# Moving the layer norms' Newton rounds from VectorE to GpSimd and their scaling to ScalarE, in a two-layer decoder

## The chip, the cores and the metric

The kernel runs on one core of a Trainium2 chip. The metric is the device time of one execution in microseconds (us); lower is better. TensorE does the matmuls, VectorE (DVE), ScalarE (ACT) and GpSimd (POOL) work on tiles of 128 partitions, and SyncE starts the transfers. Each engine runs its own instruction stream in order, and the streams meet at semaphores.

## The reference, cut to what matters

Eight sequences of 256 tokens of width 128 go through two decoder layers. Six sublayers follow one another, each with a residual and a layer norm without gain or offset:

```
def _layernorm(x, axis=-1, eps=1e-05):
    m = jnp.mean(x, axis=axis, keepdims=True)
    v = jnp.var(x, axis=axis, keepdims=True)
    return (x - m) / jnp.sqrt(v + eps)

x = _layernorm(x + _L0_attn_ref(x, ...))      # 16 heads of 8, causal, rotary
x = _layernorm(x + _L0_xattn_ref(x, ctx_768)) # 1 head of 128 over 1601 context rows
x = _layernorm(x + _L0_ffn_ref(x, ...))       # 32 experts, 8 chosen, and a shared one
x = _layernorm(x + _L1_attn_ref(x, ...))      # 16 heads of 8, causal, relative positions
x = _layernorm(x + _L1_xattn_ref(x, ctx_768)) # 12 heads of 64 over 1601 context rows, masked
x = _layernorm(x + _L1_ffn_ref(x, ...))       # 2 of 8 experts are used
```

So there are 6 norms for each of 8 sequences, 48 in all, and each must be complete before its sublayer's successor starts.

## The kernel before, in words

Every engine has a generator for each sublayer, cut into pieces by `yield`. `weave` runs two lists of pieces together, always the same on every engine: the "stream", which is the 12-head cross attention of one sequence, and the "fronts", which are the five smaller sublayers of the next sequences. While one sequence is in its cross attention, the next one goes through the fronts. For sequence b the order of the fronts is: sublayer 0 (self attention), 1 (context attention), then the last feed-forward of sequence b-2, then 2 (experts), 3 (second self attention). The order is fixed when the program is built; `WEIGHT` says how much of the stream goes between two pieces of a front.

A stream step (`cross_steps`, one of 84 in a sequence) is, on TensorE, one or two matmuls for a row maximum (`part_max`, L872), six for scores (L901 to L903), and six for values (L916 to L918) of the step but one before. ScalarE takes the exponential of a step's scores (`exps`, L1220), GpSimd subtracts its rounded half (`sub`, L1336, tile `xp_l`), and VectorE reduces the maxima (`reduce_part`, L1685). TensorE's values of step n wait for GpSimd's subtraction of step n; its next maxima wait for VectorE's reduction of earlier ones, since they share banks of PSUM.

A norm takes the last `NORM` = 6 pieces of its sublayer, called N0 to N5 below. TensorE, ScalarE and GpSimd have nothing to do in them, so only stream steps run there: about five of them lie between N0 and the piece behind N5. VectorE's `normalise` fills them: N0 the statistics (L1505, L1510), N1 the variance plus epsilon and a first estimate of its inverse root by the shift of the number's bits (L1515, L1518, L1520), N2 to N4 one Newton round each (L1524, L1526, L1528), and N5 the scaling of both 128x128 tiles of x (L1535, tiles `xsf`, `xsx`, `xst`, `ys`). Every instruction of the chain waits for the one before it through a semaphore (`step`, `settle`). Right behind N5 TensorE transposes the result (`transposes`, L642), ScalarE copies the transpose (`stream`, L1133, tile `xt_f`) and the next sublayer begins. A norm is named by n: 1 and 4 end the self attentions, 2 the context attention, 3 the experts, 5 the cross attention (its pieces lie in stream steps 5 to 10 of the next sequence), 6 the last feed-forward, whose result goes to the output.

Of the kernel before, what the change touches and what calls it, by code (L numbers as in the profile page):

```python
# [43 lines left out]
P = 128  # L44
# [94 lines left out]
STEPS = (114, 123, 328, 50, 41)  # L139
# [22 lines left out]
def decoder_kernel(nc, d, out, dve_steps):  # L162

    ctx = ExitStack()
    with ctx:
# [125 lines left out]
        carrier = sb("carrier", [P, 1])  # L291

# [111 lines left out]
        xs_ready = [count(f"xs_ready{n}") for n in range(7)]  # L404

# [720 lines left out]
        def _(act):  # L1126
# [7 lines left out]

            def self_attention(b, i):
# [43 lines left out]
                for _ in range(1 + QUOTIENTS + NORM):  # L1179
                    yield  # L1180

# [50 lines left out]
            def context_attention(b):  # L1232

                stream(b, 1)
                context_high(b)
                yield
                query(b, 0, 0)
                yield
                for piece in range(5):
                    if piece == TOKENS_AT:  # L1240
                        tokens_high(b)
                    yield
                row(b, 0, 0)
# [6 lines left out]
                for _ in range(1 + NORM):  # L1250
                    yield
# [14 lines left out]
            def cross_steps(b, h_from, h_to):  # L1266

                for h in range(h_from, h_to):
                    for p in range(NPAIR):
                        bn, hn = b.next_head(h + 1)  # L1270
                        if p == 6 and bn is not None:
                            row(bn, 1, hn)
                            b3, h3 = b.next_head(h + 3)
                            if b3 is not None:
                                query(b3, 1, h3)
                        exps(b, 1, h, p)
                        if p == 1 and h > 0:
                            sums(b, 1, h - 1)
                        elif p == 1 and not b.known(0):
                            sums(b.plus(-1), 1, XH - 1)  # L1280
                        if h == CUT and p == 4 and not b.known(NB - 1):
                            stream(b.plus(1), 4)
                        yield

            def cross_end(b):
# [3 lines left out]
                for _ in range(1 + NORM):  # L1289
                    yield  # L1290

            def experts(b):
# [19 lines left out]
                for _ in range(NORM):  # L1312
                    yield

            def last_ffn(b):
# [6 lines left out]
                for _ in range(NORM):  # L1322
                    yield
# [11 lines left out]
        def _(pool):  # L1335
            sub = lambda out, a, b_: nc.gpsimd.tensor_tensor(out, a, b_, ALU.subtract)  # L1336

            def idle(n):
                for _ in range(PIECES[n]):
                    yield  # L1340

            def attention_low(b, i):
# [10 lines left out]
                for _ in range(after):  # L1353
                    yield

            def context_attention(b):
# [23 lines left out]
                for _ in range(2 + NORM):  # L1380
                    yield

            def cross_steps(b, h_from, h_to):

                for n in range(h_from * NPAIR, h_to * NPAIR):
# [3 lines left out]
                    sub(xp_l[0:k_, n % 3, 0:w], xp_slot(1, n)[0:k_, 0:w], xp_high(n, k_, 0, w)).then_inc(xa_l[1].sem, 1)  # L1389
                    yield  # L1390

            run(pool, lambda n, b: [lambda: attention_low(b, 0), lambda: context_attention(b), lambda: idle(2), lambda: attention_low(b, 1),
                                 lambda: cross_steps(b, 0, CUT), lambda: idle(5), lambda: cross_steps(b, CUT, XH), lambda: idle(7),
                                 lambda: idle(8), lambda: idle(9)][n]())


        @block.vector
        def _(dve):
# [13 lines left out]
            v.memset(trib[:], 0.0).then_inc(dve_self, 1)  # L1412
            dve.wait_ge(dve_self, 9)
# [87 lines left out]
            def normalise(b, n, side, res):  # L1501

                st6, mv, nr, nri, xs = side.st6, side.mv, side.nr, side.nri, source[n]
                for t in range(QT):
                    m = v.bn_stats(st6[:, t, :], res[:, t, :])  # L1505
# [3 lines left out]
                for t in range(QT):  # L1509
                    m = v.bn_aggr(mv[:, t, :], st6[:, t, :])  # L1510
                step(m)
                settle()
                yield
                var, y, q = nr[:, 0, :], nri[:].bitcast(F32), nr[:, 1, :]
# [7 lines left out]
                yield  # L1522
                for _ in range(3):
                    step(stt(q, y, -0.5, y, ALU.mult, ALU.mult))  # L1524
                    settle()
                    step(tt(q, q, var, ALU.mult))  # L1526
                    settle()
                    step(stt(y, q, 1.5, y, ALU.add, ALU.mult))  # L1528
                    settle()
                    yield  # L1530
                if n == 6:

                    dve.wait_ge(x_out.sem, b.n * 16 + 16)
                for t in range(QT):
                    m = ts(xs[:, t, :], res[:, t, :], mv[:, t, 0:1], y[:, t:t + 1], ALU.subtract, ALU.mult)  # L1535
                m.then_inc(xs_ready[n].sem, 1)
                yield
# [531 lines left out]
```

## Time and profile before

| | |
|---|---|
| median of 3 runs | 2263.66 us (2257.88 to 2267.17) |
| the profiled execution | 2256.6 us, span of the profile 2254.6 us |
| TensorE | 1949.8 us busy, 86% of the span |
| VectorE | 1416.5 us, 63% |
| GpSimd | 971.9 us, 43% |
| ScalarE | 817.8 us, 36% |
| mean granted TensorE clock | 0.934 of full |

The span runs from the first to the last instruction; the device time has 2.0 us around it. From the third sequence on the work repeats from sequence to sequence with a period of about 269 us, so one period can be read for all.

### The profile page before, as it was taken

How to read it: one execution, taken by the hardware profiler on the slowest of the kernel's cores; microseconds unless marked ns; L12 is line 12 of the kernel's file. 1: busy time of each engine (PE TensorE's matmuls, PEld its weight loads, DVE VectorE, ACT ScalarE, POOL GpSimd, SP SyncE). 2: the span in 40 equal slices, each digit the busy share in tenths (PEclk: the TensorE clock that was granted, in tenths of full speed). 3: DMA queues.
4: the chain of work that ended last, by engine and by line, in shares of the span. 5: the costliest groups of instructions: out<-in, count | busy, mean ns of one | idle time of the engine just before them, and what ended most of it. 6: DMA issues, size and time to landing. Idle time of an engine off the chain costs nothing.

```text
span 2254.6 us, 40952 instructions
## 1 busy us (share of the span) xinstructions
PE 1949.8 (86%) x14696; PEld 1498.9 (66%) x14696; DVE 1416.5 (63%) x3800; ACT 817.8 (36%) x1665; POOL 971.9 (43%) x988
## 2 busy tenths in 40 slices
PE   5686889898888889888898888989889898989997
PEld 3453568667766677566686676766767666767886
DVE  5555667656775577755766557764677656775554
ACT  2222333334333434324343343333433334433442
POOL 2202443455335553336434463344533555335554
PEclk7677899999999999899999999999999999999998
DMA  5000000000000000000000000000000000000000
GB/s 166 25 0 1 14 13 1 1 2 25 3 1 1 4 26 1 1 3 15 15 1 1 1 25 4 1 2 2 25 4 1 1 1 1 4 1 1 1 3 4
DMA packets 24110, 22.68 MB, mean 10 GB/s; under 512 B 16266, under 2 KB 22132, under 8 KB 23412
## 3 DMA queue, kind: packets, MB, share of 16 engines
q1 hardware_dynamic: 23892, 19.89, 3.2%
q8 instruction: 123, 2.02, 0.4%
q14 instruction: 95, 0.78, 0.1%
HBM read 18.83 MB, written 1.05 MB: 9 GB/s over the span
## 4 chain that ended last, share of the span: by engine, by line
PE 50%; DVE 22%; issue 17%; POOL 7%; ACT 3%; DVEq 0%; POOLq 0%; ACTq 0%
POOL xp_l L1336 4%; PE ps L901 4%; PE ps L916 4%; PE ps L917 3%; PE ps L918 3%; PE ps L903 3%; PE ps L902 3%; POOL pr_l L1336 3%; PE ps L872 3%; PE ps L1062 3%; DVE xmax_x L1685 3%; PE ps L1049 2%; PE ps L1050 2%; DVE smax L1603 2%; PE ps L867 1%
## 5 line engine op out<-in xcount | busy, mean ns | idle before, releaser
L1336 POOL TENSOR_TENSOR xp_l<-xp 128x512 f16<-128x512 f32 (+1 forms) x672 | 670.9, 999 | 1030.5 <-ACT xp L1220 1029.9
L1220 ACT ACTIVATE xp<-ps 128x512 f32<-128x512 f32 (+1 forms) x672 | 379.4, 565 | 711.0 <-PE ps L903 710.5
L1685 DVE TENSOR_REDUCE xmax_x<-ps 128x1 f32<-128x512 f32 x576 | 394.8, 688 | 277.4 <-PE ps L872 257.2
L1336 POOL TENSOR_TENSOR pr_l<-pr 128x512 f16<-128x512 f32 (+1 forms) x248 | 250.6, 1031 | 215.4 <-ACT pr L1176 197.3
L916 PE MATMUL ps<-xp,cx_tok 128*97 128x256 bf16 (+1 forms) x624 | 177.1, 284 | 7.8 <-ACT xo_x L1230 7.6
L916 PE MATMUL ps<-xp,c_tok 128*97 128x256 bf16 (+1 forms) x624 | 177.1, 284 | 7.4 <-ACT xo_x L1230 7.4
L917 PE MATMUL ps<-xp,c_tok 128*97 128x256 bf16 (+1 forms) x624 | 175.7, 282 | 0.0
L917 PE MATMUL ps<-xp,cx_tok 128*97 128x256 bf16 (+1 forms) x624 | 175.5, 281 | 0.0
L901 PE MATMUL ps<-xq_h,cx_hl 99*128 99x256 f16 (+1 forms) x624 | 175.5, 281 | 0.0
L901 PE MATMUL ps<-xq_h,c_hl 99*128 99x256 f16 (+1 forms) x624 | 175.4, 281 | 0.0
L903 PE MATMUL ps<-xq_h,cx_hl 96*128 96x256 f16 (+1 forms) x624 | 175.3, 281 | 0.0
L903 PE MATMUL ps<-xq_h,c_hl 96*128 96x256 f16 (+1 forms) x624 | 175.0, 281 | 0.0
L902 PE MATMUL ps<-xq_l,cx_hl 99*128 99x256 f16 (+1 forms) x624 | 173.8, 279 | 0.0
L902 PE MATMUL ps<-xq_l,c_hl 99*128 99x256 f16 (+1 forms) x624 | 173.6, 278 | 0.0
L918 PE MATMUL ps<-xp_l,cx_tok 128*97 128x256 f16 (+1 forms) x624 | 173.1, 277 | 0.0
L918 PE MATMUL ps<-xp_l,c_tok 128*97 128x256 f16 (+1 forms) x624 | 173.0, 277 | 0.0
L1603 DVE TENSOR_REDUCE smax<-ps 128x2 f32<-128x512 f32 (+1 forms) x192 | 123.8, 687 | 43.8 <-PE ps L722 41.1
L1176 ACT ACTIVATE pr<-ps 128x512 f32<-128x512 f32 x192 | 104.2, 594 | 107.9 <-PE ps L759 107.8
L872 PE MATMUL ps<-c_hl,xq_h 99*128 99x512 f16 x288 | 114.3, 400 | 22.9 <-DVE xmax_x L1685 22.1
L872 PE MATMUL ps<-cx_hl,xq_h 99*128 99x512 f16 x288 | 113.0, 392 | 18.6 <-DVE xmax_x L1685 18.6
L772 PE MATMUL ps<-pr,vm 128*128 128x128 bf16 (+1 forms) x512 | 119.0, 253 | 5.3 <-POOL pr_l L1336 2.7
L773 PE MATMUL ps<-pr,vm 128*128 128x128 bf16 (+1 forms) x512 | 117.6, 250 | 0.0
(330 smaller groups left out, 4224.2 us busy)
## 6 DMA issues: line engine op xcount, KB each, us to landing
ct<-in_ctxT SPq DMA_DIRECT2D x8, 600.4 KB
raw_tok<-in_ctx SPq DMA_DIRECT2D x8, 576.0 KB
c_wg<-in_wg SPq DMA_DIRECT2D x1, 1088.0 KB, 7.8
c_wu<-in_wu SPq DMA_DIRECT2D x1, 1088.0 KB, 9.9
c_wd<-in_wd SPq DMA_DIRECT2D x1, 1088.0 KB, 5.0
xin<-in_x SPq DMA_DIRECT2D x8, 128.0 KB, 2.1
out<-ys SPq DMA_DIRECT2D x8, 128.0 KB, 1.9
c_wd<-in_sel SPq DMA_DIRECT2D x1, 768.0 KB
```

The costliest lines, as they stand in the source:

```text
L772: mm(o, value_of(v_h, kt, h), high, start=(g == 0 and k == 0), stop=False, skip_group_check=True)
L872: mm(bank(PART_BANK[q], P, 0, n), xq_h[:, h, t * P:(t + 1) * P], contexts[b.odd].h[:, k0:k0 + n], start=True, stop=True).then_inc(xa_x[1]. ...
L901: mm(o, c.h[:, cols], xq_h[:, h, :], start=(j == 0), stop=False, skip_group_check=True)
L902: mm(o, c.h[:, cols], xq_l[:, h, :], start=False, stop=False, skip_group_check=True)
L903: m = mm(o, c.l[:, cols], xq_h[0:DC, h, :], start=False, stop=True, skip_group_check=True)
L916: mm(o, c.tok_h[0:k_, kt, :], xp_high(n, k_, j * SEQ, SEQ), start=(kt == 0), stop=False, skip_group_check=True)
L917: mm(o, c.tok_l[0:k_, kt, :], xp_high(n, k_, j * SEQ, SEQ), start=False, stop=False, skip_group_check=True)
L918: m = mm(o, c.tok_h[0:k_, kt, :], xp_l[0:k_, n % 3, j * SEQ:(j + 1) * SEQ], start=False, stop=(kt == NK - 1), skip_group_check=True)
L1220: fn(xp_slot(i, n)[0:k_, 0:w], bank(first_bank + n % 2, k_, 0, w), ACT.Exp, scale=scale).then_inc(xa_e[i].sem, 1)
L1336: sub = lambda out, a, b_: nc.gpsimd.tensor_tensor(out, a, b_, ALU.subtract)
L1603: red(smax[:, t, heads[0]:heads[-1] + 1:LANES], tiles(bank((6, 7, 5)[g % 3]), (t + 1) * P), AX.X, ALU.max).then_inc(sa_xd[i].sem, 1)
L1685: red(cross.xmax[:, t, c:c + 1], bank(PART_BANK[q], P, 0, PARTS[c][1]), AX.X, ALU.max).then_inc(xa_xd[1].sem, 1)
```

## The change: the rounds on GpSimd, the scaling on ScalarE

VectorE's `normalise` keeps the statistics and adds three instructions: variance plus epsilon, the first estimate in one operation (the bits times -0.5 plus a constant, in place of a shift and a subtraction), and the variance times -0.5. All of it stands in N0; the last one tells GpSimd through the semaphore `nv`. GpSimd's `rounds` makes the three Newton rounds of four operations each in N1, N2 and N3, and in N3 two more, for minus the mean times the root: 14 operations on 128x2 numbers, each waiting for the one before through `nw`. ScalarE's `normalise` waits in N5 for the fourteenth and scales both tiles with scale and bias from two small tiles. The pieces keep their places in the weave, and TensorE's program is the same.

```
@@ scalar @@
+            def normalise(b, n, side, res):
+                for _ in range(NORM - 1):
+                    yield
+                if n == 6:
+                    act.wait_ge(x_out.sem, b.n * 16 + 16)
+                act.wait_ge(nw[n].sem, nw[n].at(b, 14))
+                y = side.nri[:].bitcast(F32)
+                for t in range(QT):
+                    m = fn(source[n][:, t, :], res[:, t, :], ACT.Identity, bias=side.nr[:, 1, t:t + 1], scale=y[:, t:t + 1])
+                m.then_inc(xs_ready[n].sem, 1)
+                yield
@@ gpsimd @@
+            def rounds(b, n, side):
+                done = 0
+                def then(m):
+                    m.then_inc(nw[n].sem, 1)
+                    nonlocal done
+                    done += 1
+                    if done < 14:
+                        pool.wait_ge(nw[n].sem, nw[n].at(b, done))
+                var, y, q = side.nr[:, 0, :], side.nri[:].bitcast(F32), side.nr[:, 1, :]
+                g = nc.gpsimd
+                yield
+                pool.wait_ge(nv[n].sem, nv[n].at(b, 1))
+                for last in (False, False, True):
+                    then(g.tensor_tensor(q, y, y, ALU.mult))
+                    then(g.tensor_tensor(q, q, var, ALU.mult))
+                    then(g.tensor_tensor(q, q, fixed[:, 0, :], ALU.add))
+                    then(g.tensor_tensor(y, y, q, ALU.mult))
+                    if last:
+                        then(g.tensor_tensor(q, side.mv[:, :, 0], y, ALU.mult))
+                        then(g.tensor_tensor(q, q, fixed[:, 1, :], ALU.mult))
+                    yield
+                yield
+                yield
@@ gpsimd, cross_steps (ScalarE's has the same two lines, behind exps) @@
+                norm = None if b.known(0) else rounds(b.plus(-1), 5, cross)
                 for n in range(h_from * NPAIR, h_to * NPAIR):
                     ...
                     sub(xp_l[0:k_, n % 3, 0:w], ...).then_inc(xa_l[1].sem, 1)
+                    if not b.known(0) and 5 <= n < 5 + NORM:
+                        next(norm)
                     yield
@@ vector, normalise @@
                 for t in range(QT):
-                    m = v.bn_stats(st6[:, t, :], res[:, t, :])
+                    m = v.bn_stats(side.st6[:, t, :], res[:, t, :])
                 ...
-                yield
-                step(ts(var, mv[:, :, 1], EPS, None, ALU.add))
-                settle()
-                step(ts(nri[:], nr[:, 0, :].bitcast(I32), 1, None, ALU.logical_shift_right))
-                settle()
-                step(ts(nri[:], nri[:], -1.0, float(0x5F3759DF), ALU.mult, ALU.add))
-                settle()
-                yield
-                for _ in range(3):
-                    step(stt(q, y, -0.5, y, ALU.mult, ALU.mult))
-                    settle()
-                    step(tt(q, q, var, ALU.mult))
-                    settle()
-                    step(stt(y, q, 1.5, y, ALU.add, ALU.mult))
-                    settle()
-                    yield
-                if n == 6:
-                    dve.wait_ge(x_out.sem, b.n * 16 + 16)
-                for t in range(QT):
-                    m = ts(xs[:, t, :], res[:, t, :], mv[:, t, 0:1], y[:, t:t + 1], ALU.subtract, ALU.mult)
-                m.then_inc(xs_ready[n].sem, 1)
-                yield
+                step(ts(side.nr[:, 0, :], side.mv[:, :, 1], EPS, None, ALU.add))
+                settle()
+                step(ts(side.nri[:], side.nr[:, 0, :].bitcast(I32), -0.5, float(0x5F3759DF), ALU.mult, ALU.add))
+                settle()
+                ts(side.nr[:, 0, :], side.nr[:, 0, :], -0.5, None, ALU.mult).then_inc(nv[n].sem, 1)
+                for _ in range(NORM):
+                    yield
```

## Rows read from the trace of the kernel before

**Rows 1.** The page: the span, and each engine's busy time.

```profile
span 2254.6 us, 40952 instructions
PE 1949.8 (86%) x14696; PEld 1498.9 (66%) x14696; DVE 1416.5 (63%) x3800; ACT 817.8 (36%) x1665; POOL 971.9 (43%) x988
```

**Rows 2.** TensorE's waits in one period (1043.75 to 1312.58 us): total, times, longest.

```profile
PE ps L872 <- DVE xmax_x L1685: 6.2, 9, 1.6
PE ps L867 <- DVE xmax_x L1685: 3.8, 3, 2.2
```

**Rows 3.** Busy time of each engine in two stretches with norms, and in that whole period.

```profile
1097.00:1107.00 10.00, 8.46 (x69) 7.06 (x69) 8.94 (x32) 3.63 (x7) 5.54 (x6) 1.00 0.01 2
1174.50:1186.00 11.50, 9.38 (x74) 7.25 (x73) 9.96 (x26) 4.20 (x10) 5.82 (x6) 1.00 0.00 1
sum 268.83, PE 237.44 PEld 184.42 DVE 175.94 ACT 101.92 POOL 121.49; mean PE 26.38 PEld 20.49 DVE 19.55 ACT 11.32 POOL 13.50
```

**Rows 4.** VectorE's timeline at the end of norm 6 (start us, duration us).

```profile
1105.01 0.70 DVE L1524 SCALAR_TENSOR_TENSOR nr_f<-nri_f 128x2 f32<-128x2 f32 x1
...
1106.24 1.35 DVE L1535 TENSOR_SCALAR ys<-res_f,mv_f,nri_f 128x128 f32<-128x128 f32 x2
1107.51 0.68 DVE L1685 TENSOR_REDUCE xmax_x<-ps 128x1 f32<-128x512 f32 x1
```

**Rows 5.** TensorE's timeline: waits beside norm 6 and beside norm 4.

```profile
1108.24 0.39 PE L872 MATMUL ps<-cx_hl,xq_h 99*128 99x512 f16 x1 [1.56 <-DVE xmax_x L1685]
1251.34 0.68 PE L867 MATMUL ps<-xt_x,a_mat 128*99 128x256 f32 x2 [2.21 <-DVE xmax_x L1685]
```

**Rows 6.** Norm 3 of that period, from the timelines of all four engines.

```profile
1175.99 0.15 DVE L1510 BATCH_NORM_AGGREGATE mv_f<-st_f 128x2 f32<-128x6 f32 x1
1176.52 0.37 ACT L1220 ACTIVATE xp<-ps 65x256 f32<-65x256 f32 x1
1176.97 0.61 POOL L1336 TENSOR_TENSOR xp_l<-xp 65x256 f16<-65x256 f32 x1 [1.24 <-ACT xp L1220]
1178.78 1.04 POOL L1336 TENSOR_TENSOR xp_l<-xp 128x512 f16<-128x512 f32 x1 [1.20 <-ACT xp L1220]
1180.33 1.04 POOL L1336 TENSOR_TENSOR xp_l<-xp 128x512 f16<-128x512 f32 x1 [0.51 <-ACT xp L1220]
1182.26 0.39 PE L872 MATMUL ps<-cx_hl,xq_h 99*128 99x512 f16 x1 [0.75 <-DVE xmax_x L1685]
1185.20 0.44 PE L642 MATMUL ps<-c_ident,xsf 128*128 128x128 f32 x2 [1.21 <-DVE xsf L1535]
```

**Rows 7.** The second-last norm of the run, with no stream beside it.

```profile
2237.11 0.49 DVE L1505 BATCH_NORM_STATS2 st_x<-res_x 128x6 f32<-128x128 f32 x2
2237.74 0.15 DVE L1510 BATCH_NORM_AGGREGATE mv_x<-st_x 128x2 f32<-128x6 f32 x1
2237.92 0.17 DVE L1515 TENSOR_SCALAR nr_x<-mv_x 128x2 f32<-128x2 f32 x1
2238.12 0.17 DVE L1518 TENSOR_SCALAR nri_x<-nr_x 128x2 int32<-128x2 int32 x1
...
2240.30 0.60 DVE L1535 TENSOR_SCALAR xst<-res_x,mv_x,nri_x 128x128 f32<-128x128 f32 x2
2240.95 0.69 PE L642 MATMUL ps<-c_ident,xst 128*128 128x128 f32 x2 [4.73 <-DVE xst L1535]
```

**Rows 8.** TensorE's waits for norms between 50 and 225 us, in the first sequence.

```profile
PE ps L642 <- DVE xsf L1535: 9.9, 3, 4.3
```

**Rows 9.** GpSimd's subtraction by shape: count, busy us, mean ns.

```profile
L1336 POOL TENSOR_TENSOR pr_l<-pr 128x512 f16<-128x512 f32 x240 | 246.0, 1045 | 215.4 <-ACT pr L1176 197.3 <-ACT pr L1220 17.8
L1336 POOL TENSOR_TENSOR pr_l<-pr 65x256 f16<-65x256 f32 x8 | 4.9, 611 | 0.0
```

**Rows 10.** ScalarE's groups: a copy, and an activation with a pointer for its bias.

```profile
L1133 ACT COPY xt_f<-ps 128x256 f32<-128x256 f32 x40 | 15.0, 374 | 78.4 <-PE ps L642 78.4
L1149 ACT ACTIVATE qk_h<-ps,w1b 128x256 f16<-128x256 f32 x16 | 7.3, 475 | 9.7 <-PE ps L660 9.7
```

More of the change, by code:

```diff
@@ L138 @@
 PART_BANK = [4, 0, 0, 4, 0, 4]
-STEPS = (114, 123, 328, 50, 41)
+STEPS = (74, 83, 208, 30, 21)
 SLOT = 32
@@ L291, in decoder_kernel @@
         carrier = sb("carrier", [P, 1])
+        fixed = sb("fixed", [P, 2, QT])
         qk_h = sb("qk_h", [P, 2, SEQ], F16)
@@ L404, in decoder_kernel @@
         xs_ready = [count(f"xs_ready{n}") for n in range(7)]
+        nv = [count(f"nv{n}") for n in range(7)]
+        nw = [count(f"nw{n}", 14) for n in range(7)]
         def both(name, per):
@@ L1178, in self_attention @@
                         yield
-                for _ in range(1 + QUOTIENTS + NORM):
+                for _ in range(1 + QUOTIENTS):
                     yield
+                yield from normalise(b, 3 * i + 1, front, front.res[0])
             def context_high(b):
@@ L1249, in context_attention @@
                 yield
-                for _ in range(1 + NORM):
-                    yield
+                yield
+                yield from normalise(b, 2, front, front.res[0])
             def cross_start(b):
@@ L1266, in cross_steps @@
             def cross_steps(b, h_from, h_to):
+                norm = None if b.known(0) else normalise(b.plus(-1), 5, cross, cross.res[b.plus(-1).odd])
                 for h in range(h_from, h_to):
@@ L1276, in cross_steps @@
                         exps(b, 1, h, p)
+                        if not b.known(0) and 5 <= NPAIR * h + p < 5 + NORM:
+                            next(norm)
                         if p == 1 and h > 0:
@@ L1288, in cross_end @@
                 yield
-                for _ in range(1 + NORM):
-                    yield
+                yield
+                yield from normalise(b, 5, cross, cross.res[b.odd])
             def experts(b):
@@ L1311, in experts @@
                 yield
-                for _ in range(NORM):
-                    yield
+                yield from normalise(b, 3, front, front.res[0])
             def last_ffn(b):
@@ L1321, in last_ffn @@
                     yield
-                for _ in range(NORM):
-                    yield
+                yield from normalise(b, 6, front, front.res[0])
             def folding(_):
@@ L1338, in idle @@
             def idle(n):
-                for _ in range(PIECES[n]):
+                for _ in range(n):
                     yield
+            def rounds(b, n, side):
[20 more added lines that the diff above has]
+                yield
+                yield
             def attention_low(b, i):
@@ L1352, in attention_low @@
                         yield
-                for _ in range(after):
+                for _ in range(1 + QUOTIENTS):
                     yield
+                yield from rounds(b, 3 * i + 1, front)
             def context_attention(b):
@@ L1379, in context_attention @@
                     yield
-                for _ in range(2 + NORM):
-                    yield
+                yield
+                yield
+                yield from rounds(b, 2, front)
             def cross_steps(b, h_from, h_to):
+                norm = None if b.known(0) else rounds(b.plus(-1), 5, cross)
                 for n in range(h_from * NPAIR, h_to * NPAIR):
@@ L1389, in cross_steps @@
                     sub(xp_l[0:k_, n % 3, 0:w], xp_slot(1, n)[0:k_, 0:w], xp_high(n, k_, 0, w)).then_inc(xa_l[1].sem, 1)
+                    if not b.known(0) and 5 <= n < 5 + NORM:
+                        next(norm)
                     yield
-            run(pool, lambda n, b: [lambda: attention_low(b, 0), lambda: context_attention(b), lambda: idle(2), lambda: attention_low(b, 1),
-                                 lambda: cross_steps(b, 0, CUT), lambda: idle(5), lambda: cross_steps(b, CUT, XH), lambda: idle(7),
-                                 lambda: idle(8), lambda: idle(9)][n]())
+            run(pool, lambda n, b: [lambda: attention_low(b, 0), lambda: context_attention(b), lambda: chain(idle(PIECES[2] - NORM), rounds(b, 3, front)), lambda: attention_low(b, 1),
+                                 lambda: cross_steps(b, 0, CUT), lambda: chain(idle(PIECES[5] - NORM), rounds(b, 6, front)), lambda: cross_steps(b, CUT, XH), lambda: idle(PIECES[7]),
+                                 lambda: idle(PIECES[8]), lambda: chain(idle(PIECES[9] - NORM), rounds(b, 5, cross))][n]())
         @block.vector
@@ L1412, in _ @@
             v.memset(trib[:], 0.0).then_inc(dve_self, 1)
+            v.memset(fixed[:, 0, :], 1.5)
+            v.memset(fixed[:, 1, :], -1.0)
             dve.wait_ge(dve_self, 9)
```

7 lines of the change are left out of this document (1 added, 6 removed).

## The prediction

> **What bounds the kernel now.** I read the page first [rows 1]: TensorE is busy for 86% of the span, VectorE for 63%, GpSimd for 43%, ScalarE for 36%. No engine but TensorE is near full, so the time is TensorE's work plus its waits. The list of TensorE's waits over one period [rows 2] shows for what: VectorE's row maxima, twelve waits with 10.0 us together, ahead of everything else. The busy time by stretches [rows 3] shows where VectorE is short: over the period of 268.8 us it is busy for 176 us, but beside the norms it is busy for 8.94 us of 10 and for 9.96 of 11.5 (the sum counts overlapping instructions double, so this is full). VectorE's timeline says how a norm holds TensorE up [rows 4, 5]: the reduction that frees the bank of the next maxima starts at 1107.51, behind the scaling of norm 6 (1106.24, 1.35 us) and a Newton round, and TensorE, which came to it at 1106.69, waits 1.56 us. Beside norm 4 the same takes 2.21 us. Beside norm 3 there are 0.75 us for a reduction and 1.21 us for the scaled tile itself [rows 6]. Adding such waits over the five norm stretches of a period (TensorE's timeline, nine waits, from 0.3 to 2.2 us) gives 8.6 us. That is the most that a relief of VectorE by norms can give back, 3.2% of a period.
>
> Where no stream runs, a norm lies wholly on the path [rows 7, 8]: from the first statistics at 2237.11 to the end of the scaling at 2240.90 it takes 3.79 us, and TensorE waits 4.73 us. This is so for the four norms of the first sequence and the last two of the run.
>
> **What leaves VectorE.** The three rounds are nine instructions, one every 0.20 us (in [rows 7] L1515 and L1518 start 0.20 us apart, and so do the others), so 1.8 us; the scaling is 0.60 us; the shift and subtraction become one instruction, while the factor -0.5 is new, so that is nothing. Undisturbed this is 2.4 us for each norm. Beside GpSimd's subtraction it is more: the first instruction of a round took 0.70 us and the scaling 1.35 us in place of 0.16 and 0.60 [rows 4], and norms in the stream have 4 to 6.4 us of their own. The 528 instructions removed thus take about 150 us off VectorE's 1416 us, but only the 8.6 us a period above are TensorE's waits.
>
> The page SBUF — State Buffer of the Trainium skill (section Who interferes with whom) says that a VectorE instruction with two SBUF inputs, or in a two-port mode, is held for the whole of a GpSimd instruction that reads SBUF, and the reverse. The durations in [rows 4] agree. By that rule the new GpSimd instructions can hold VectorE too, but each only for its own short duration.
>
> **What GpSimd gets.** No row of before shows a 128x2 operation on GpSimd. The same subtraction takes 1045 ns for 512 elements a partition and 611 for 256 [rows 9]; the straight line through both meets zero elements at 611 - (1045 - 611) = 177 ns. To that comes the release, since each operation waits for the one before: ScalarE's exponential ends at 1176.89 and GpSimd starts at 1176.97 [rows 6], 0.08 us. I take 0.18 + 0.08 = 0.26 us an operation, 3.64 us for fourteen. Bounds: if a wait of GpSimd for itself is as quick as one of VectorE for itself (0.04 us between instructions in [rows 7]), 0.22 us; from the other side, twice VectorE's whole step of 0.20 us, 0.40 us. GpSimd has room on average (121 of 269 us a period [rows 3]), and six norms add 6 x 3.64 = 22 us. In the stretch it has not: about five subtractions of 1.04 us and 3.64 us lie in 8 to 10 us, and a subtraction behind a round waits for it.
>
> **What ScalarE gets.** Two activations of 128x128 with two pointers. A copy of 128x256 takes 374 ns, one with a pointer 475 [rows 10]; half the width with a pointer is some 0.35 us, and I take 0.65 us for both. ScalarE has room, but it stands in order: until GpSimd's fourteenth operation is done, the exponentials and the copy of the transpose behind it wait. The bounds are 0.5 and 0.9 us.
>
> **The walk through norm 3** [rows 6]. VectorE's last statistics end at 1176.14; three instructions at 0.20 us release GpSimd at 1176.8. It is in a subtraction until 1177.58, makes round one until 1178.62, the subtraction of 1178.78 until 1179.82, then rounds two and three with no stream between (ten operations) until 1182.42. The subtraction that ran at 1180.33 now ends at 1183.46. TensorE needs that one for the values ahead of the transposes; it would have been there at about 1182.7 without its wait of 0.75 us, and so waits until 1183.5, as late as it was before. The scaled tile is ready at 1182.5 + 0.65 = 1183.2, so the transposes start behind the values at 1184.1 in place of 1185.20: 1.1 us gained. The same walk, with the pieces' order in `weave`, gives: norm 1, 0.8 us gained (a wait of 0.88 us for a reduction goes, and GpSimd is in time); norm 4, 0.3 gained, since the wait of 2.21 us goes but ScalarE then waits for GpSimd until about 1253.3 and the next copy with it; norm 6, 0.4 gained, for the wait of 1.56 us goes and is nearly replaced by one for a late subtraction; norms 2 and 5, which overlap, 0.4 lost, as the copy L1133 for the last feed-forward stands behind the scaling of norm 2. The sum is 2.2 us a period. Six periods give 13.2 us, and the second sequence, which has norms 1, 3 and 4 beside a stream, some 1.5: 14.7 us.
>
> **The exposed norms.** In [rows 7] the last statistics end 0.78 us after the start; the three instructions bring it to 1.38, GpSimd to 1.38 + 3.64 + 0.08 = 5.10, ScalarE to 5.75. Against 3.79 that is 1.96 us more, for six norms 11.8 us.
>
> **The sum.** 11.8 - 14.7 = -2.9 us on the profiled 2256.6 us, 2253.7 us. The median of the runs, 2263.66 us, lies 7.1 us above that execution, so I forecast 2260.8 us, rounded 2261. Half a per cent, 11 us, is about what a measurement of this kernel can tell from no change.
>
> How it hangs on GpSimd's step: at 0.22 us the walks give 3.6 us a period, and the exposed norms cost 1.4 us each: -25 + 8 = -17 us. At 0.30 a period loses 0.3 us, and with 2.4 us each: +2 + 14 = +16 us. At 0.35, where late subtractions and the late scaling stop TensorE in every norm but 3, a period loses 3.7 us: +26 + 19 = +45 us.
>
> **Rivals.** (1) Faster: GpSimd's step is 0.22 us or less, or the relief reaches more than my walks count. For it speaks that VectorE is full in just these stretches; the limit is all 8.6 us a period, -52 + 8 = -44 us, or 2220 us; the case centres on 2240. Against it, the rounds stand in GpSimd's queue ahead of subtractions that TensorE needs. (2) Slower: GpSimd's dependent step is long, 0.35 us, and the rounds become what the stretch waits for: 2309 us. It decides from 0.29 us on, where the sum passes +11 us. For it speaks that GpSimd's time for nothing is a line's end, not a row, and that fourteen steps stand in a chain. Against it speaks the slope that holds for both shapes. The GPSIMD Engine Reference of the Trainium skill (section Engine selection) says that for elementwise work of two inputs GpSimd is about half as fast as VectorE, and that VectorE should have it. Read as a rule on a whole step, it would make each 0.40 us; the same step, taken above from VectorE's row alone, would end near 2330 us. (3) The change does nothing, as the removed work was hidden: this ends within the forecast's band, and the waits in [rows 5] speak against it.
>
> **Chances.** The forecast's case (step 0.24 to 0.28 us) 0.35, the faster rival 0.32, the slower one 0.33. So faster by over 0.5% 0.32, within 0.5% 0.35, slower 0.33. The range for eight in ten reaches into both rivals: from 2235 (the faster one short of its limit) to 2308 (the slower one's 0.35 us). The likeliest case's own range is 2250 to 2272.
>
> **What would show it.** Right: GpSimd's 128x2 groups at 0.16 to 0.20 us, starts 0.26 us apart; VectorE's busy time near 1265 us; the waits for L1685 beside norms 4 and 6 gone; in their place small waits for `xp_l` or for `xt_f`; the exposed norms 5.7 us long, TensorE's last wait for a norm near 6.7 us. Wrong: starts 0.35 us apart or more, TensorE's values waiting for L1336 by the tens of us, or ScalarE standing before its scaling for 3 us and more in each norm.

## The result and the profile after

The changed kernel takes 2276.05 us (median of ten runs, 2266.22 to 2279.89), the kernel before beside it 2256.56 us (ten runs, 2242.4 to 2267.17). The ratio of the two kernels' runs is 1.0074, with a 95% interval from 1.0058 to 1.0091: slower by 0.74%, some 17 us (the medians alone lie 19.5 us apart). The range of the prediction holds the time. The forecast of no change, 2261 us, was wrong, and its sum of -2.9 us has the wrong sign. The 7.1 us that the forecast put on top came from a median of three runs; over ten runs of the kernel before that median is 2256.56 us, so they were no part of the change.

The page of the changed kernel, span and busy time, answers to [rows 1]. Its profiled execution took 2278.66 us, and its mean granted TensorE clock is 0.926 of full where before it was 0.934.

```profile
span 2276.9 us, 40980 instructions
PE 1963.1 (86%) x14696; PEld 1507.8 (66%) x14696; DVE 1276.4 (56%) x3274; ACT 853.4 (37%) x1761; POOL 1095.1 (48%) x1660
```

VectorE lost 140 us of work, as intended, and GpSimd gained 123 us. TensorE has the same 14696 matmuls, yet 13 us more busy time; its idle time, the span less the busy time, grew by 9 us (304.8 to 313.8). So part of the loss isn't in a wait, but in matmuls that run slower.

TensorE's waits over the whole run (total us, times, longest). Of this view and of those below only the rows that the text reads are shown.

```profile
PE ps L919 <- POOL xp_l L1354: 25.5, 24, 1.9
PE ps L875 <- DVE xmax_x L1718: 20.8, 32, 1.6
...
PE ps L1115 <- ACT xt_f L1136: 16.0, 7, 2.6
...
PE ps L870 <- DVE xmax_x L1718: 10.2, 10, 2.8
```

The same view of the kernel before:

```profile
PE ps L872 <- DVE xmax_x L1685: 40.6, 58, 1.6
...
PE ps L867 <- DVE xmax_x L1685: 28.5, 24, 2.8
...
PE ps L1112 <- ACT xt_f L1133: 3.9, 7, 0.6
```

Line by line: the waits for maxima that the change was to remove fell from 69.1 to 31.0 us (L872 and L867 before, L875 and L870 after). Two new ones stand against that: 25.5 us for GpSimd's late subtractions, which had no row in this view of before, and 16.0 us for the copy of the transpose that the last feed-forward needs, where it was 3.9 us.

What one norm does is seen at norm 2, together with the copy of norm 5's transpose for the last feed-forward. In the kernel before, this place lies at 1088 to 1095 us, ahead of the first stretch of [rows 3], which holds norm 6:

```profile
1092.09 0.38 PE L642 MATMUL ps<-c_ident,xst 128*128 128x128 f32 x2
1092.50 0.37 ACT L1133 COPY xt_f<-ps 128x256 f32<-128x256 f32 x1 [0.29 <-PE ps L642]
1093.02 0.36 PE L1112 MATMUL ps<-c_f_gate,xt_f 128*128 128x8 f32 x2 [0.56 <-ACT xt_f L1133]
1093.24 0.68 PE L1113 MATMUL ps<-f_m,xt_f 128*128 128x256 f32 x2
...
1094.62 0.60 DVE L1535 TENSOR_SCALAR xsf<-res_f,mv_f,nri_f 128x128 f32<-128x128 f32 x2
```

The copy comes right behind the transposes (`xst` is norm 5's result, `xsf` here norm 2's), and the scaling of norm 2 on VectorE comes later without touching it. The same place of the changed kernel:

```profile
1100.30 0.86 ACT L1147 ACTIVATE xst<-res_x,nr_x,nri_x 128x128 f32<-128x128 f32 x2
1100.48 0.20 POOL L1376 TENSOR_TENSOR nr_f<-nri_f 128x2 f32<-128x2 f32 x1 [0.51 <-DVE nr_f L1568]
...
1101.65 1.04 POOL L1354 TENSOR_TENSOR xp_l<-xp 128x512 f16<-128x512 f32 x1 [0.16 <-POOL nri_f L1379]
...
1103.68 0.38 PE L645 MATMUL ps<-c_ident,xst 128*128 128x128 f32 x2
...
1105.12 0.20 POOL L1382 TENSOR_TENSOR nr_f<-nr_f,fixed 128x2 f32<-128x2 f32 x1
1105.35 0.88 ACT L1147 ACTIVATE xsf<-res_f,nr_f,nri_f 128x128 f32<-128x128 f32 x2 [1.55 <-POOL nr_f L1382]
1106.13 0.35 ACT L1136 COPY xt_f<-ps 128x256 f32<-128x256 f32 x1
1106.63 0.36 PE L1115 MATMUL ps<-c_f_gate,xt_f 128*128 128x8 f32 x2 [2.57 <-ACT xt_f L1136]
1106.84 1.16 PE L1116 MATMUL ps<-f_m,xt_f 128*128 128x256 f32 x2
```

Read it from the end. TensorE waits 2.57 us for the copy L1136. The transposes that this copy reads began at 1103.68 and were done by about 1104.1. ScalarE could have copied then, but the scaling of norm 2 stands ahead of the copy in its queue, and that waits for GpSimd's fourteenth operation, which ends at 1105.32. The copy has nothing to do with norm 2; it belongs to the cross attention's result of the sequence two before. The rounds' starts lie 0.27 us apart (1100.48 and, in the row behind it, 1100.75), and the pair of activations takes 0.88 us.

TensorE then runs slowly. The pair of L1116 at 1106.84 takes 1.16 us, where the pair of L1113 took 0.68. Over the whole run, by shape (count, busy us, mean ns, idle before), the kernel before and then the changed one:

```profile
L1113 PE MATMUL ps<-f_m,xt_f 128*128 128x256 f32 x32 | 11.7, 456 | 0.0
L1112 PE MATMUL ps<-c_f_gate,xt_f 128*128 128x8 f32 x32 | 5.4, 242 | 3.9 <-ACT xt_f L1133 3.9
```

```profile
L1116 PE MATMUL ps<-f_m,xt_f 128*128 128x256 f32 x32 | 16.9, 628 | 0.0
L1115 PE MATMUL ps<-c_f_gate,xt_f 128*128 128x8 f32 x32 | 6.4, 273 | 16.0 <-ACT xt_f L1136 16.0
```

Busy time by stretches of the changed kernel has the clock that was granted (the column behind POOL): 1.00 up to the wait, 0.61 over the four microseconds from 1106.

```profile
1102.00:1106.00 4.00, 2.06 (x20) 1.62 (x18) 1.74 (x6) 1.25 (x3) 3.30 (x12) 1.00 0.00 0
1106.00:1110.00 4.00, 3.37 (x11) 2.50 (x11) 0.37 (x3) 0.70 (x3) 1.31 (x2) 0.61 0.01 2
```

Of the two levels (1.2 and 2.4 GHz), TensorE thus had the lower one for most of that stretch, having waited 2.57 us before. The clock was lower at this place in five of the six sequences after, in none before.

There is a second such place, behind norm 6. There TensorE waits for two late subtractions, 0.62 and 1.86 us (rows further down), and over the 12 us around norm 6's scaling the granted clock was 0.86 in five of the six sequences, where it was 1.00 in all six before.

Norm 3 of the changed kernel answers to [rows 6]:

```profile
1192.88 0.15 DVE L1561 BATCH_NORM_AGGREGATE mv_f<-st_f 128x2 f32<-128x6 f32 x1
1199.70 3.04 POOL L1354 TENSOR_TENSOR xp_l<-xp 128x512 f16<-128x512 f32 x3
1199.78 0.88 ACT L1147 ACTIVATE xsf<-res_f,nr_f,nri_f 128x128 f32<-128x128 f32 x2 [1.00 <-POOL nr_f L1382]
1200.80 0.32 PE L919 MATMUL ps<-xp,cx_tok 128*97 128x256 bf16 x1 [1.10 <-POOL xp_l L1354]
1201.51 0.38 PE L645 MATMUL ps<-c_ident,xsf 128*128 128x128 f32 x2
```

From the end of the last statistics to the transposes it was 1176.14 to 1185.20, 9.1 us; now it is 1193.03 to 1201.51, 8.5 us. That is a gain of 0.6 us (1.1 predicted), and behind the rounds GpSimd works off three subtractions in a row, with TensorE waiting 1.10 us for the first. The 25.5 us for subtractions are 2.48 us at norm 6 and 1.10 us at norm 3 in each of six periods, and 4.0 us ahead of these periods and behind them.

A norm with no stream beside it, the second-last of the run, answers to [rows 7]:

```profile
2256.04 0.20 POOL L1376 TENSOR_TENSOR nr_x<-nri_x 128x2 f32<-128x2 f32 x1 [4.29 <-DVE nr_x L1568]
2259.60 0.20 POOL L1382 TENSOR_TENSOR nr_x<-nr_x,fixed 128x2 f32<-128x2 f32 x1
2259.83 0.88 ACT L1147 ACTIVATE xst<-res_x,nr_x,nri_x 128x128 f32<-128x128 f32 x2 [6.97 <-POOL nr_x L1382]
2260.76 0.69 PE L645 MATMUL ps<-c_ident,xst 128*128 128x128 f32 x2 [7.07 <-ACT xst L1147]
```

TensorE waits 7.07 us where it waited 4.73. From the first operation to the end of the fourteenth are 3.76 us (3.64 predicted), and from the statistics' start at 2254.57 to the scaling's end 6.14 us (5.75 predicted, 3.79 before).

### The profile page after: what moved, and what is told of

It reads as the page before. It is cut to its first block, busy times and chain, and to the rows that moved or that the text cites. A ratio compares the mean times of both kernels' runs of the same rounds, so it can differ in the third digit from the quotient of the medians.

```text
span 2276.9 us, 40980 instructions
## 1 busy us (share of the span) xinstructions
PE 1963.1 (86%) x14696; PEld 1507.8 (66%) x14696; DVE 1276.4 (56%) x3274; ACT 853.4 (37%) x1761; POOL 1095.1 (48%) x1660
## 4 chain that ended last, share of the span: by engine, by line
PE 53%; DVE 17%; issue 14%; POOL 12%; ACT 3%; POOLq 0%; DVEq 0%; ACTq 0%
POOL xp_l L1354 5%; PE ps L919 4%; PE ps L904 4%; PE ps L920 4%; PE ps L906 4%; PE ps L905 3%; PE ps L921 3%; PE ps L875 3%; PE ps L1065 3%; PE ps L1052 2%; POOL pr_l L1354 2%; PE ps L1053 2%; DVE xmax_x L1718 2%; PE ps L870 2%; PE ps L775 2%
## 5 line engine op out<-in xcount | busy, mean ns | idle before, releaser
L919 PE MATMUL ps<-xp,cx_tok 128*97 128x256 bf16 (+1 forms) x624 | 178.3, 286 | 19.5 <-POOL xp_l L1354 11.7
L875 PE MATMUL ps<-c_hl,xq_h 99*128 99x512 f16 x288 | 115.2, 403 | 13.5 <-DVE xmax_x L1718 12.7
L775 PE MATMUL ps<-pr,vm 128*128 128x128 bf16 (+1 forms) x512 | 119.4, 254 | 5.2 <-POOL pr_l L1354 2.5
L1724 DVE TENSOR_REDUCE xmax_x<-ps 128x2 f32<-128x130 f32 x96 | 28.3, 295 | 169.8 <-PE ps L881 169.4
L875 PE MATMUL ps<-cx_hl,xq_h 99*128 99x512 f16 x288 | 114.5, 398 | 8.2 <-DVE xmax_x L1718 8.2
```

The source lines that it names most:

```text
L775: mm(o, value_of(v_h, kt, h), high, start=(g == 0 and k == 0), stop=False, skip_group_check=True)
L875: mm(bank(PART_BANK[q], P, 0, n), xq_h[:, h, t * P:(t + 1) * P], contexts[b.odd].h[:, k0:k0 + n], start=True, stop=True).then_inc(xa_x[1]. ...
L919: mm(o, c.tok_h[0:k_, kt, :], xp_high(n, k_, j * SEQ, SEQ), start=(kt == 0), stop=False, skip_group_check=True)
```

## The experiments

Two theories went in. A: the loss is made by ScalarE's order, where the copy for the last feed-forward stands behind norm 2's scaling, with the fall of TensorE's clock behind the wait. B: it is made by GpSimd's rounds, which hold up the stream's subtractions and the exposed norms. All ratios are to the kernel before on the same chip, with their 95% intervals; 0.1% is 2.3 us. Kernels are compared through these ratios, and a difference between two of them carries both intervals. There are ten runs of each kernel, but five of e2, six of e5 and e12, and four of e7, e10 and e11.

| kernel | what it is | ratio | interval | median us |
|---|---|---|---|---|
| changed | all of the change | 1.0074 | 1.0058 to 1.0091 | 2276.05 |
| e1 | estimate in one operation alone | 0.9934 | 0.9913 to 0.9955 | 2239.64 |
| e2 | e1, scaling on ScalarE | 1.0048 | 1.0015 to 1.0081 | 2263.47 |
| e3 | e1, rounds on GpSimd | 0.9965 | 0.9942 to 0.9989 | 2243.87 |
| e4 | changed, copy ahead of norm 2's scaling | 0.9994 | 0.9973 to 1.0014 | 2252.03 |
| e5 | changed, matmuls in that wait | 1.0067 | 1.0035 to 1.0099 | 2270.25 |
| e6 | changed, exposed norms all on VectorE | 1.0016 | 0.9991 to 1.0041 | 2259.06 |
| e7 | e1, rounds of norms 1, 3, 4, 5 on GpSimd | 0.9871 | 0.9833 to 0.9909 | 2225.68 |
| e8 | e3, exposed norms on VectorE | 0.9916 | 0.9891 to 0.9940 | 2235.64 |
| e9 | e4 and e6 together | 0.9930 | 0.9908 to 0.9952 | 2238.09 |
| e10 | changed, a fourth round | 1.0314 | 1.0265 to 1.0363 | 2322.72 |
| e11 | e1, rounds of norms 1, 3, 4 on GpSimd | 0.9849 | 0.9804 to 0.9895 | 2221.00 |
| e12 | e7, scaling of 1 and 3 on ScalarE | 0.9906 | 0.9877 to 0.9935 | 2233.40 |

**e1, e2, e3: the three parts of the change apart.** e1 is the kernel before with this edit alone (it also sets two small constants at the start, which it doesn't use):

```diff
-                step(ts(nri[:], nr[:, 0, :].bitcast(I32), 1, None, ALU.logical_shift_right))
-                settle()
-                step(ts(nri[:], nri[:], -1.0, float(0x5F3759DF), ALU.mult, ALU.add))
+                step(ts(nri[:], nr[:, 0, :].bitcast(I32), -0.5, float(0x5F3759DF), ALU.mult, ALU.add))
                 settle()
```

e2 adds ScalarE's `normalise`, with VectorE's rounds and one more VectorE operation for minus the mean times the root. e3 adds GpSimd's `rounds` in place of it, with twelve operations, and VectorE waits for the twelfth before its own scaling.

> The kernel before with the first estimate in one operation and nothing else. Each norm loses one VectorE instruction of 0.20 us. Theory A (the loss is ScalarE's scaling of norm 2 standing in front of the copy of the transpose) and theory B (the loss is GpSimd's rounds standing in front of its subtractions) both say: six exposed norms 1.2 us shorter, the rest hidden or nearly, 1 to 4 us faster than before, not to be told from no change.

> Rounds on VectorE as before, the estimate in one operation, only the scaling on ScalarE (VectorE makes minus the mean times the root in one more instruction). Theory A: the copy for the last feed-forward waits behind the scaling of norm 2, whose rounds end even later on VectorE, so TensorE waits 2 us or more for it in each period and its clock falls for a while: 10 to 20 us slower than before. Theory B: no rounds in GpSimd's queue, VectorE 30 to 60 us less busy: 0 to 10 us faster than before.

> The rounds on GpSimd (12 operations a norm), the scaling on VectorE. Theory A: no scaling in front of the copy on ScalarE, the wait for the copy is back at 0.56 us: within 5 us of before, the exposed norms (some 1.5 us longer each, six of them) being paid by the stream. Theory B: TensorE still waits some 25 us in all for the tile xp_l, and VectorE in addition stands before its scaling until GpSimd is done: 15 to 30 us slower than before.

e1 was a miss: it gains 0.66%, 15 us (10 to 20 by the interval), and not one to four. Of this 48 x 0.2 = 9.6 us would be the removed instruction itself, if it were on the path in every norm. In the two profiled executions TensorE's idle time is 9.3 us less (295.5 to 304.8) and its busy time 8.2 us less. TensorE's waits for maxima in e1 fell from 69.1 to 64.6 us:

```profile
PE ps L888 <- DVE xmax_x L1772: 33.0, 51, 1.6
PE ps L883 <- DVE xmax_x L1772: 31.6, 26, 2.8
```

The mean granted clock over the runs is 0.938 (0.9365 for the kernel before beside it), so nearly the same; what makes the part of the 15 us over 9.6 no run shows.

Against e1, the scaling on ScalarE costs 1.14%, 26 us (17 to 35), and the rounds on GpSimd 0.31%, 7 us (0 to 14, so hardly told from nothing). e2 has the wait of theory A, with VectorE's rounds and none on GpSimd:

```profile
PE ps L1128 <- ACT xt_f L1149: 17.2, 7, 2.8
```

e2 is 0.48% slower than the kernel before, 11 us, as A said (10 to 20 slower; B 0 to 10 faster). So ScalarE's order makes the wait, whoever is late ahead of the scaling. The wait itself is 13.3 us more than in e1 (3.9 us), about half of the 26. In e3 that wait is back at 3.9 us, and TensorE waits 17.4 us for subtractions; that row is B's:

```profile
PE ps L932 <- POOL xp_l L1373: 17.4, 23, 1.3
```

Yet e3 is 0.35% faster than the kernel before, 8 us. A said within 5 us, B 15 to 30 us slower: the late subtractions are there, but by themselves they don't make the loss.

**e4: the copy first.** The scaling of norm 2 is taken out of its place and put behind the copy for the last feed-forward, in six sequences; VectorE waits at its next piece until the scaling is done.

```diff
             def last_ffn(b):
                 stream(b, 5)
+                if not b.known(NB - 2, NB - 1):
+                    scale_two(b.plus(2))
                 yield
```

> The changed kernel, but for the six norms 2 that have a last feed-forward behind them ScalarE copies the transpose first and scales after it. Theory A: TensorE's wait for the copy falls from 2.6 to 0.6 us in each of six periods, and one fall of the clock a period goes with it: 12 to 25 us faster than the changed kernel, so -8 to +5 us against before. Theory B: the waits for xp_l stay; at most 5 us faster than the changed kernel.

Against the changed kernel it is 0.80% less, 18 us (12 to 24), or 3 us for each of the six. The wait is what it was before, and so are the matmuls behind it (11.7 us, 456 ns, and 5.4 us, 242 ns):

```profile
PE ps L1128 <- ACT xt_f L1149: 3.9, 7, 0.6
```

At this place the rows give 16.0 - 3.9 = 12.1 us of waiting, 16.9 - 11.7 = 5.2 and 6.4 - 5.4 = 1.0 us of slow matmuls, 18.3 us together. That this meets the 18 us so well is partly luck: the two profiled executions themselves lie 31.7 us apart, with 17.6 us less idle time and 14.1 us less busy time of TensorE.

**e5: work in the wait.** To see the clock's part by itself, TensorE makes 20 matmuls whose result nobody reads before it waits for the copy.

```diff
+                for _ in range(20):
+                    mm(bank(6, P, 0, SEQ), identb[:], qk_h[:, 0, :].bitcast(BF16), start=True, stop=True)
                 pe.wait_ge(xt_ready[5].sem, xt_ready[5].at(b, 1))
```

> The changed kernel with 20 idle matmuls of 256 columns (some 2.2 us, results overwritten) on TensorE between the transposes for the last feed-forward and its wait for their copy, so that the 2.6 us of that wait are filled and not idle. Theory C (about half of the loss is TensorE's clock, which falls to half for 3.4 us and more after such a wait): the fall at that place is gone, 1.7 us or more a period, 8 to 15 us faster than the changed kernel, so about 1.002 of before. Theory A alone (the waits themselves are the loss): the same time as the changed kernel or a few us more.

```profile
L1126 PE MATMUL ps<-qk_h,identb 128*128 128x256 bf16 x160 | 20.0, 283 | 0.0
...
L1131 PE MATMUL ps<-f_m,xt_f 128*128 128x256 f32 x32 | 10.7, 421 | 0.0
L1130 PE MATMUL ps<-c_f_gate,xt_f 128*128 128x8 f32 x32 | 5.2, 234 | 1.6 <-ACT xt_f L1151 1.6
```

The slow matmuls at this place are gone (628 to 421 ns), and the mean granted clock over the runs is 0.9355, where it is 0.925 in the changed kernel and 0.936 before. So in this kernel it is TensorE's idling ahead of them that brings the lower clock. The time is only 0.07% less than the changed kernel's by the ratios, and the intervals overlap; the 8 to 15 us expected if the clock made half of the loss did not come. The fillers fill more than the wait: 20.0 us for 16.0 - 1.6 = 14.4 us, so 5.6 us were lost against the 7.4 us that the matmuls gained (6.2 and 1.2). The timing thus doesn't resolve the clock's share. The 6.2 us in e4's rows is what those two lines show of it. TensorE's whole busy time doesn't settle the rest: it is 14.1 us less in e4 than in the changed kernel and 12.7 less in e5 without its fillers, but e9 and e6, which differ by the same repair as e4 and the changed kernel, have 1956.5 and 1956.8 us.

**e6: the exposed norms.** The rounds and the scaling of the first sequence's four and of the last sequence's two stay on VectorE; all others are as changed.

```diff
+def on_gpsimd(b, n):    # and on_scalar the same
+    return not (b.known(0) and n in (1, 2, 3, 4)) and not (b.known(NB - 1) and n in (5, 6))
```

> The changed kernel, but the six norms without a stream beside them (four of the first sequence, the last two of the run) are wholly on VectorE, with the estimate in one operation. Each measured 6.13 us in the changed kernel and 3.8 to 4.25 before: 6 x 2.1 = 13 us faster than the changed kernel, 1.002 of before, whatever theory holds for the stream.

0.58% less than the changed kernel, 13 us (6 to 20) for six norms, 2.2 us each (predicted 1.96).

**e8, e9: do the parts add?** e8 is e3 with the exposed norms on VectorE; e9 is e4 and e6 in one.

> As the run with all rounds on GpSimd and the scaling on VectorE (0.9965 of before), but the six exposed norms wholly on VectorE. Six times some 1.3 us less: 0.993 of before. If the falls of the clock in the first sequence hang on these norms too, 0.990.

> The changed kernel with two repairs together: the copy ahead of the scaling of norm 2 (0.9994 of before alone) and the exposed norms on VectorE (1.0016 alone, against 1.0074). If the two costs are separate places that add up: 0.9994 - 0.0058 = 0.9936 of before, within 0.003.

e9 is at 0.9930, where 0.9994 and 1.0016 against 1.0074 add up to 0.9936. Within the intervals the two losses add up. But e9 is no better than e1, at 0.9934: with both repaired, all that the rest of the change does beside the stream is worth -1 us, with 7 us either way. The profiled executions show why. TensorE's idle time is 12.7 us less in e9 (282.8 to 295.5), so the relief of VectorE did come; its busy time is 14.9 us more, and the mean granted clock over ten runs is 0.934 in e9 and 0.938 in e1. Behind norm 6 the clock was below 1.00 in five of six sequences in e9 and in none in e1.

**e10: is GpSimd's chain on the path?** A fourth round, four more operations, in every norm. This changes the work: the root is refined once more.

```diff
-                for last in (False, False, True):
+                for last in (False, False, None, True):
```

> The changed kernel with a fourth Newton round on GpSimd (four operations more in each norm, 4 x 0.275 = 1.1 us, the result stays the same). If the chain on GpSimd is on TensorE's path beside every norm: 48 x 1.1 = 53 us slower than the changed kernel, 1.031 of before. If only in the exposed norms and in two or three of six: 25 to 35 us, 1.018 to 1.023. If only in the exposed ones: 7 us, 1.010.

48 norms x 4 x 0.274 = 53 us were added. By the ratios the kernel is slower by 54 us (uncertain by 12), by the medians by 47, and the two profiled executions lie 38 us apart. So most norms' chains on GpSimd are on the path, those in the stream too. The rows show it as late subtractions and late copies:

```profile
PE ps L932 <- POOL xp_l L1373: 48.3, 32, 2.9
...
PE ps L1128 <- ACT xt_f L1149: 23.5, 7, 3.8
```

The four operations, 1.1 us, show nearly whole beside four norms of a period: the copy behind norm 2 waits 3.8 us (2.57 in the changed kernel), the late subtraction of norm 6 2.94 (1.86), that of norm 3 2.17 (1.10), and beside norm 1 there is a new wait of about 1.0 us. Norms 4 and 5 show less. That and the exposed norms make some 33 of the 38 us.

**e7, e11, e12: which norms gain from it.** All scaling stays on VectorE, the exposed norms stay there whole, and GpSimd has the rounds of some norms alone.

```diff
+def on_gpsimd(b, n):    # e11; e7 has n in (1, 3, 4, 5)
+    return n in (1, 3, 4) and not (b.known(0) and n in (1, 2, 3, 4)) and not (b.known(NB - 1) and n in (5, 6))
```

> Rounds on GpSimd (12 operations) only for norms 1, 3, 4 and 5 beside a stream; norms 2 and 6 and the exposed ones on VectorE; every scaling on VectorE; the estimate in one operation. If the gain of moving lies beside norms 1, 3, 4 (waits for maxima) and its loss beside 2 and 6 (late subtractions in front of TensorE's values): faster than the estimate alone, 0.988 to 0.993 of before. If late subtractions cost as much as the maxima give back: as the estimate alone, 0.993 to 0.996.

> As the mixed kernel (rounds on GpSimd for norms 1, 3, 4 and 5, 0.9871 of before), but norm 5 on VectorE as well. Norm 5 ends with 1.1 us to spare before TensorE needs it, but its rounds on VectorE stand in front of the start of norm 2 (1.4 us): 5 to 8 us slower than the mixed kernel, 0.990, if that counts; the same 0.987 if not.

> The mixed kernel with the scaling of norms 1 and 3 on ScalarE (14 operations on GpSimd for all four). Two more operations are 0.55 us and ScalarE's pair takes 0.87 us against VectorE's 0.6 to 1.4: within 0.3% of the mixed kernel either way, 0.985 to 0.990, if the seat of the scaling matters only where another sublayer's copy stands behind it.

e11 is the fastest, 1.51% faster than the kernel before and 0.85%, 19 us (8 to 31), better than e1. The rounds of norms 2, 5 and 6 on GpSimd as well (e8) are 0.67%, 15 us (4 to 27), worse than e11. Norm 5 alone (e7) isn't told apart from e11, so the loss seems to come with norms 2 and 6; but e8 against e7, which differ by just these two, is 10 us with an interval that reaches nothing. No run parts norm 2 from norm 6. TensorE's waits in e11:

```profile
PE ps L896 <- DVE xmax_x L1780: 35.3, 51, 1.6
...
PE ps L891 <- DVE xmax_x L1780: 12.8, 17, 2.8
...
PE ps L940 <- POOL xp_l L1381: 5.4, 10, 0.9
```

Against e8:

```profile
PE ps L896 <- DVE xmax_x L1780: 23.0, 44, 1.6
PE ps L940 <- POOL xp_l L1381: 17.2, 23, 1.3
...
PE ps L891 <- DVE xmax_x L1780: 10.6, 11, 2.8
```

e8 has 14.5 us fewer waits for maxima and 11.8 us more for subtractions; that balance is no loss. Of the 11.8 us, 11.5 are at norm 6, two late subtractions of 0.61 and 1.30 us in each of six periods; none is at norm 2. In all, TensorE's idle time is 2.1 us less in e8 than in e11, and its busy time 15.3 us more (1954.5 and 1939.2 us). So in this pair the loss is wholly in slower matmuls. The mean granted clock over the runs is 0.933 in e8 and 0.942 in e11, and behind the late subtractions of norm 6 it falls. Over the 12 us around norm 6's scaling it was 0.72, 0.86 and 0.72 in the first three periods of e8 and 1.00 in the other three, and 1.00 in all six of e11 and of e1. The third of e8 (the clock is the column behind POOL):

```profile
1103.32:1115.32 12.00, 10.40 (x56) 7.75 (x54) 7.73 (x27) 2.88 (x7) 4.80 (x9) 0.72 0.04 12
```

e12, with two scalings on ScalarE, is 0.35% above e7, but their intervals overlap.

## Why the prediction was wrong, step by step

The parts as the runs give them, in us of some 2257: the estimate -15 (e1), the copy behind norm 2 +18 (e4), the exposed norms +13 (e6). That makes +16 of the measured +17, so for all else in the stream about +1 is left, with some 10 us either way. The prediction's -2.9 us was +11.8 for the exposed norms, +2.4 for norms 2 and 5 (six periods of 0.4), nothing for the estimate, and -17.1 for norms 1, 3, 4 and 6. So two terms failed by some 16 to 18 us each, the copy's and the gain of the rest, and a gain of 15 us that was put at nothing hid one of them. That the time still lay in the range is luck in that sense.

**"Norms 2 and 5, which overlap, 0.4 lost, as the copy L1133 for the last feed-forward stands behind the scaling of norm 2."** This is the first step that failed. The mechanism was right, at the place named; its size was 3 us a period, 18 us in all, and not 0.4 (a net of norms 2 and 5, whose parts the prediction doesn't give). Three things were too small. The chain ahead of the copy is longer, with 0.274 us a step and a pair of 0.88 us, some 0.4 us together. The transposes were ready by about 1104.1, so that the whole rest of norm 2, 2 us, lay between them and the copy. And a slower TensorE behind the wait was in no term: 6.2 us by the rows of L1115 and L1116.

**"The shift and subtraction become one instruction, while the factor -0.5 is new, so that is nothing."** This is true of VectorE's count, but not of the time. Alone, the one-operation estimate gains 15 us. The prediction had itself shown VectorE full beside the norms [rows 3], so that 0.2 us there can be 0.2 us of TensorE. In the changed kernel this gain is used up by the others.

**"The sum is 2.2 us a period."** For norms 1, 3 and 4 the walk was about right: 14.7 us were forecast (13.2 in six periods, 1.5 in the second sequence), and e11, which has just these norms' rounds on GpSimd (with the scaling still on VectorE), gains 19 us over e1. The waits for maxima of [rows 5] beside norms 4 and 6 are indeed gone. The second step that failed is **"norm 6, 0.4 gained"**: with norms 2, 5 and 6 on GpSimd too, 15 us are lost again, and the rows put this at norm 6. There the rounds hold up the stream's subtractions, and e10 shows that GpSimd has little slack beside the norms, though it is busy for 48% of the span. **"Nearly replaced by one for a late subtraction"** should have been a wait of 0.62 and then of 1.86 us beside norm 6 in place of 1.56, and the lower clock behind them, which was in no term here either:

```profile
1119.00 0.32 PE L919 MATMUL ps<-xp,cx_tok 128*97 128x256 bf16 x1 [0.62 <-POOL xp_l L1354]
1122.62 0.32 PE L919 MATMUL ps<-xp,cx_tok 128*97 128x256 bf16 x1 [1.86 <-POOL xp_l L1354]
```

**The exposed norms, 1.96 us each, 11.8 in all:** right, 13 us (6 to 20) in e6.

**"I take 0.18 + 0.08 = 0.26 us an operation."** It is 0.195 + 0.078, from the group's mean and from the starts:

```profile
L1377 POOL TENSOR_TENSOR nr_f<-nr_f 128x2 f32<-128x2 f32 x120 | 23.4, 195 | 9.4
```

The step is 0.274 us (the mean over the fourteen starts of the chain from 2256.04 to 2259.60). A line through two shapes, carried to nothing, came within 10% of the duration. By the prediction's own slope (-2.9 us at 0.26, +16 us at 0.30) the mis-sized step would explain some 7 us. The GPSIMD Engine Reference of the Trainium skill (section Engine selection) has GpSimd about half as fast for work of two inputs. On the step as a whole this case shows 0.274 to 0.20 us, a factor of 1.4 and not 2, and the 0.35 us of the slower rival wasn't reached. The kernel came out slower mainly by another mechanism than that rival's.

**ScalarE's pair, 0.65 us:** 0.86 to 0.88 us, within the bounds of 0.5 and 0.9. The mean of one is 486 ns:

```profile
L1147 ACT ACTIVATE xsf<-res_f,nr_f,nri_f 128x128 f32<-128x128 f32 x48 | 21.0, 486 | 50.0 <-POOL nr_f L1382 50.0
```

**"That is the most that a relief of VectorE by norms can give back"** (8.6 us a period, 3.2%): no run contradicts it as a bound. The waits for maxima fell by 38 us over the run, 25 us of them came back as waits for subtractions in the changed kernel, and the best kernel made 1.5%.

**The signs.** VectorE's busy time is 1276 us (1265 said), the waits for L1685 beside norms 4 and 6 are gone, the last wait for a norm is 7.07 us (6.7 said). Of the signs for wrong, one was there in full: 25.5 us of values waiting for the subtraction. But "small waits for `xt_f`" stood among the signs for right, and this wait, not small, was the largest single loss.

**What stays open:** the part of e1's 15 us over 9.6; how much the clock costs in all behind the copy's wait; why it fell behind norm 6 in some sequences and not in others; and how norms 2 and 6 share e8's loss, since the rows name norm 6 but no run parts them.

## What to carry to other kernels

A step that goes to an emptier engine goes into an in-order queue, and what counts is the instruction behind it: here a copy that belonged to another sequence waited 2 us for a norm's rounds, and that cost 18 us. Move the step only where it frees more than it holds up (here norms 1, 3 and 4), ask at each place what stands behind it, and leave it alone where nothing else runs beside it. Look at TensorE's busy time and granted clock as well as at its waits: e9 and e8 have fewer or no more waits than e1 and e11, and no gain, since the same matmuls ran slower. Time each part by itself, since the part that I had counted as nothing was worth 15 us, and all the others together lost 32.

## What the runs showed of the hardware

- An operation on 128x2 numbers costs GpSimd 0.195 us, and 0.274 us from start to start where each waits for the one before (VectorE: 0.16 to 0.17 and 0.20 us [rows 7]).
- An activation of 128x128 from SBUF to SBUF with scale and bias from pointers takes 0.486 us, and two in a row 0.86 to 0.88, so they overlap by about 0.1 us. At half the width it takes longer than the copy of 128x256 from PSUM (374 ns [rows 10]) and as long as the activation of that shape with one pointer (475 ns).
- TensorE's granted clock was 1.00 up to a wait of 2.57 us and 0.61 in the four microseconds behind it, where the same matmuls took 628 in place of 456 ns; with the wait at 0.6 us (e4) it was 456 ns again, and with matmuls in the wait (e5) 421 ns. The fall doesn't follow each time: the same wait brought it in five of six sequences in the changed kernel, and a wait of 2.55 us in three of six in e6.
- Shorter waits did it too: behind waits of 0.61 and 1.30 us within 3.1 us (e8, norm 6) the granted clock over 12 us was 0.72 to 0.86 in three of six sequences, and 1.00 in all six where these waits were absent (e11, e1).
